# Router gate of an attention and low-rank-expert layer: operand forms of four small VectorE instructions and the place of one cast

## The diff under test

The sum of logits and router bias reads the logits in PSUM and comes before the copy of PSUM to `hs`, which shrinks from 118 to 112 columns. The sum of the two gates and the sum with 1e-6 times the denominator become `tensor_scalar` with a column as the scalar. The cast of the two indices moves from the end of `gate_a` to the start of `gate_b`.

```diff
             def evict(pa, tok):
-                ev = P.op("V", lambda v: v.tensor_copy(hs[s][:, 0:NA], pa[:, 0:NA]), tok)
-                g_, i_ = gt[s], gi[s]
-                t0 = P.op("V", lambda v: v.tensor_tensor(lg[s][:, 0:6], hs[s][:, 112:118], rbias, ALU.add),
-                          ev, w_tok["lgpad"])
+                g_ = gt[s]
+                t0 = P.op("V", lambda v: v.tensor_tensor(lg[s][:, 0:6], pa[:, 112:118], rbias, ALU.add),
+                          tok, w_tok["lgpad"])
+                ev = P.op("V", lambda v: v.tensor_copy(hs[s][:, 0:112], pa[:, 0:112]))
                 t1 = P.op("V", lambda v: v.max(g_[:, 0:8], lg[s][:]), t0)
...
             m = P.op("V", lambda v: v.max(g_[:, 24:32], g_[:, 16:24]), hm_tok[n], w_tok["lgpad"])
-            a = P.op("V", lambda v: v.tensor_tensor(g_[:, 12:13], g_[:, 24:25], g_[:, 25:26], ALU.add), m)
+            a = P.op("V", lambda v: v.tensor_scalar(g_[:, 12:13], g_[:, 24:25], g_[:, 25:26], None, ALU.add), m)
             P.op("V", lambda v: v.max_index(i_[:], g_[:, 24:32], g_[:, 16:24]))
-            b = P.op("V", lambda v: v.scalar_tensor_tensor(g_[:, 13:14], g_[:, 9:10], 1e-6, g_[:, 12:13],
-                                                           ALU.mult, ALU.add), a)
-            P.op("V", lambda v: v.reciprocal(g_[:, 46:47], g_[:, 13:14]), b)
-            gate_mid[n] = P.op("V", lambda v: v.tensor_copy(g_[:, 14:16], i_[:, 0:2]))
+            b = P.op("V", lambda v: v.tensor_scalar(g_[:, 13:14], g_[:, 9:10], 1e-6, g_[:, 12:13],
+                                                    ALU.mult, ALU.add), a)
+            gate_mid[n] = P.op("V", lambda v: v.reciprocal(g_[:, 46:47], g_[:, 13:14]), b)
             done_at(("ga", n))
 
         def gate_b(n):
 
             s = n % 2
-            g_ = gt[s]
+            g_, i_ = gt[s], gi[s]
+            c = P.op("V", lambda v: v.tensor_copy(g_[:, 14:16], i_[:, 0:2]), gate_mid[n])
             P.op("V", lambda v: v.tensor_scalar(g_[:, 32:38], iota, g_[:, 14:15], g_[:, 24:25],
-                                                ALU.is_equal, ALU.mult), gate_mid[n])
+                                                ALU.is_equal, ALU.mult), c)
```

## What the kernel has to compute

```python
x = x + _layernorm(attn(_layernorm(x), Wq, bq, Wk, bk, Wv, bv, Wl, bl, Wo, bo))   # 16 heads of 64
x = x + _layernorm(ffn(_layernorm(x), ...))
# ffn, for E = 6 experts of rank R = 16, K = 2:
base_out = jnp.einsum('bsi,oi->bso', x, base_W) + base_b
shared_out = jnp.einsum('bsr,or->bso', jnp.einsum('bsi,ri->bsr', x, shared_A), shared_B)
logits = jnp.einsum('bsi,ei->bse', x, router_W) + router_b
gate = jax.nn.softmax(logits, axis=-1)
topk_w, topk_i = jax.lax.top_k(gate, K)
sparse_w = jnp.sum(jax.nn.one_hot(topk_i, E) * topk_w[..., None], axis=-2)
sparse_w = sparse_w / (jnp.sum(sparse_w, axis=-1, keepdims=True) + 1e-06)
h = jnp.einsum('bsi,eri->bser', x, routed_A)
routed_outs = jnp.einsum('bser,eor->bseo', h, routed_B)
out = base_out + shared_out + jnp.einsum('bseo,bse->bso', routed_outs, sparse_w)
```

## Baseline

| | before |
|---|---|
| profiled execution, its own time | 1412.82 us |
| span of the slowest core in the profile | 1411.3 us |
| TensorE busy | 1317.9 us (93%) |
| ScalarE busy | 1042.0 us (74%) |
| VectorE busy | 705.3 us (50%) |
| GpSimd busy | 433.5 us (31%) |
| 750 to 1340 us: TensorE, ScalarE, VectorE, GpSimd busy | 551.75, 476.40, 403.25, 326.82 us |
| 1340 to 1411.3 us: the same | 43.52, 23.60, 44.59, 25.06 us |
| cast of the indices (L896), 32 times: shortest, median, longest | 149, 546, 2332 ns |
| first one-hot (L903), 32 times: shortest, median, longest | 276, 282, 2100 ns |
| logit sum (L870), 32 times: shortest, median, longest | 165, 227, 2156 ns |
| sum of the two gates (L891), 32 times: shortest, median, longest | 158, 160, 2045 ns |

### Its profile

How to read it: one execution, slowest core, us unless ns; L and a number is a source line. 1 busy time by engine, 2 the same in 40 slices (tenths; PEclk the granted TensorE clock), 3 DMA queues, 4 the chain that set the end, 5 groups by cost and what they waited for, 6 DMA issues and landing times.

```text
span 1411.3 us, 43965 instructions; the slowest of 8 cores (1407.9 to 1411.3 us)
## 1 busy us (share of the span) xinstructions
PE 1317.9 (93%) x17392; PEld 818.0 (58%) x17392; DVE 705.3 (50%) x1679; ACT 1042.0 (74%) x1138; POOL 433.5 (31%) x598
## 2 busy tenths in 40 slices
PE   6899999999999999999998999989999999998883
PEld 2456666666666666665555655555555555555551
DVE  0562434323332323232335676677777667667665
ACT  0367777777777777777777888878888888887651
POOL 5220101000010100000004555555556555465633
PEclk9999999999999999999999999999999999999997
DMA  9950112202020110123852212321222221222011
GB/s 131 232 162 6 54 30 73 64 17 59 15 62 19 47 43 26 25 78 92 113 114 64 77 59 72 121 71 60 77 78 82 91 77 45 86 69 86 23 62 45
DMA packets 67129, 98.90 MB, mean 70 GB/s; under 512 B 30208, under 2 KB 43904, under 8 KB 66416
## 3 DMA queue, kind: packets, MB, share of 16 engines
q1 hardware_dynamic: 56944, 83.03, 19.5%
q0 software_dynamic: 9984, 13.06, 6.8%
HBM read 76.56 MB, written 32.57 MB: 77 GB/s over the span
## 4 chain that ended last, share of the span: by engine, by line
PE 76%; DVE 7%; issue 5%; ACT 5%; DMA 3%; POOL 2%; DVEq 0%; SPq 0%; POOLq 0%; ACTq 0%
PE fb L379 34%; PE sc L1122 17%; PE av L1154 15%; ACT p_sb L1139 4%; PE fb L431 4%; DMA wvT_sb<-wvT 2%; DVE gt L896 1%; PE sc L379 1%; DVE x L812 1%; PE fb L853 1%; DMA xst<-x 1%; PE fb L776 1%; PE sc L1124 1%; POOL wl_sb L67 1%; PE fb L324 1%
## 5 line engine op out<-in xcount | busy, mean ns | idle before, releaser
L1139 ACT ACTIVATE p_sb<-sc 128x1024 bf16<-128x1024 f32 x1024 | 991.0, 1021 | 261.3 <-PE sc L1124 258.2
L1154 PEld LDWEIGHTS av<-v_sb,p_sb 128*128 128x128 bf16 x8192 | 320.8, 97 | 97.1 <-issue 2.3
L1122 PE MATMUL sc<-q_sb,k_sb 64*128 64x256 bf16 (+1 forms) x2176 | 330.6, 265 | 16.0 <-ACT p_sb L1139 14.5
L1154 PE MATMUL av<-v_sb,p_sb 128*128 128x65 bf16 x8192 | 340.1, 193 | 0.5 <-issue 0.5
L1124 PE MATMUL sc<-q_sb,k_sb 64*128 64x256 bf16 (+1 forms) x2176 | 332.8, 266 | 0.0
L1122 PEld LDWEIGHTS sc<-q_sb,k_sb 64*128 64x128 bf16 x2176 | 149.6, 94 | 82.8 <-issue 46.8
L266 POOL TENSOR_SCALAR rsa<-sta 128x1 f32<-128x1 f32 x32 | 7.3, 227 | 523.9 <-DVE sta L261 357.4
L1124 PEld LDWEIGHTS sc<-q_sb,k_sb 64*128 64x128 bf16 x2176 | 146.3, 94 | 0.0
L379 PE MATMUL fb<-wo_sb,ut 128*128 128x512 bf16 x496 | 136.1, 381 | 4.9 <-DVE gt L890 3.3
L379 PE MATMUL fb<-bw_sb,x3fm 128*128 128x512 bf16 x480 | 135.6, 383 | 1.0 <-DVE x3fm L251 0.9
L379 PE MATMUL fb<-xfm,wq_sb 128*128 128x512 bf16 x512 | 129.5, 381 | 0.0
(11 more groups left out here) (172 smaller groups left out, 1478.5 us busy)
## 6 DMA issues: line engine op xcount, KB each, us to landing
xst<-x SPq DMA_DIRECT2D x64, 512.0 KB, 5.2
out<-y_sb SPq DMA_DIRECT2D x31, 512.0 KB, 3.1
urow<-u_scr SPq DMA_DIRECT2D x30, 256.0 KB, 5.2
u_scr<-u SPq DMA_DIRECT2D x64, 64.0 KB, 2.1
q_scr<-kq SPq DMA_DIRECT2D x32, 128.0 KB, 2.5
q_sb<-q_scr SPq DMA_DIRECT2D x4, 1024.0 KB, 8.3
u_scr<-u_sb SPq DMA_DIRECT2D x7, 512.0 KB, 3.6
wkT_sb<-wkT POOLq DMA_DIRECT2D x8, 256.0 KB, 11.6
```

The lines of the kernel that those rows point to most:

```text
L1122: t.matmul(sc[slot][:, ci * w:(ci + 1) * w], k_sb[0:64, j, c * 128:(c + 1) * 128], qa[0:64], start=True, stop=True, tile_position=(0, 0))
L1139: exp_tok[g] = P.op("S", lambda a: a.activation(ps[:], sc[slot][:], AF.Exp, bias=-SHIFT, scale=1.0), tok, av_tok.get(g - 4))
L1154: r = t.matmul(av[u % 2][:, o:o + 65], ps[:, p0:p0 + 128], v_sb[:, j, c * 130 + h * 65:c * 130 + (h + 1) * 65], start=(s == 0 and h == 0 a ...
```

## Forecast, written ahead of the run

In the second half TensorE is busy 551.75 of 590 us, so only its idle time can be won: 8 to 9 us at the first transpose, 1 at the end, 0 to 2 from the logit sum, about 10, to 1401 us, range 1393 to 1408.

## Measured

The kernel now needs 0.76% less time.

The changed kernel takes 1400.72 us, the kernel before in the same comparison 1410.92 us (medians of six runs each), so 10.2 us less. The ratio is 0.9924, 95% interval 0.9911 to 0.9938; two runs of the changed kernel, with a lower granted clock on one die, are left out of it. The profiled execution took 1400.14 us (span 1398.6 us).

A forecast was written before the change was run, and what follows sets the result against it.

The forecast's parts named there:

- most of the 11.3 us should go: Transpose at L853 waiting for the first L812 eviction: moving the cast behind that eviction removes most of its 11.3 us.
- of the 7.4 us at the second eviction little should go: Transpose waiting for the second L812 eviction: little of 7.4 us goes, as the gate's second half gets longer by a cast.
- 8 to 9 us from the wait of that transpose: First transpose, which waits for the L812 eviction: gain of 8 to 9 us, the largest term of the sum.
- one us at the end: Last tile: the column sum no longer waits 1.9 us, the cast behind meets the same GpSimd addition; about 1 us kept.
- 0 to 2 us for the logit sum: Logit sum in the router's gate, 494 ns against 165, 10.5 us of stretch: its new form gains 0 to 2 us.
- the new forms do not stretch: Logit sum and column sums on VectorE: expected not to stretch, like L873 at 154 ns and sums with a PSUM operand.
- the one cause of the late eviction: Two-index cast ahead of the first L812 eviction: 888 ns on average against 149 at best, 23.6 us of stretch in 32.
- Its example: Cast at 903.30 us, ending 904.31 just after GpSimd's 1.19 us normalization; the eviction behind it starts only at 904.21.
- The way to slower: Cast meets GpSimd's 2.36 us addition in most tiles; the 7.4 us wait grows by 14 or more; 1415 us, slower 0.06.

## Review

### Why the prediction was right

The main cause of the gain: before, GpSimd's operations on SBUF held up small VectorE instructions that stand ahead of the first output-projection eviction, and a transpose on TensorE waited 11.3 us in all for that eviction. The change lets that part of the gate run unheld; the wait is 0 afterwards on all eight cores, and the time fell by 10.2 us (ratio 0.9924). That the holding is the cause is shown by two kernels that differ in one cast. With all new forms and the two-column cast back at its old place the time is 1403.04 us, and 4 casts of over 2 us are each followed by a wait. With the same cast at the same place as two casts of one column, which take 134 and 144 ns each, no such wait is left and the time is 1396.4 us, against 1411.08 for the kernel before.

- *Forecast that most of the 11.3 us should go: right.* All of it went, on each of the eight cores (11.0 to 11.9 us before, none after).
- *Forecast that of the 7.4 us at the second eviction little should go: right in size, not in sign.* That wait rose to 9.2 us in the kernel whose second half of the gate got longer by the cast. With the single-column casts in the first half it was 7.5 us.
- *Forecast of 8 to 9 us from the wait of that transpose: well sized.* The two waits gave 11.3 - 1.8 = 9.5 us; the time from the first to the last transpose of the normalized rows, the one that waited, fell by 9.2 us in the median of the eight cores (638.8 to 629.6), by 10.2 us in the profiled pair.
- *Forecast of one us at the end: right in size, in part by luck.* The stretch behind the last of these transposes fell by 1.2 us in the median of the cores (21.3 to 20.1). As forecast, the column sum of the last tile's gate is no longer held and the cast soon behind it is (0.95 us), but that shortened the gate, from its first maximum to the gated product, by only 0.4 us in the median. Another 0.4 us come since the logits no longer wait for a copy, and some 0.4 us since the copy of the last transposed rows starts earlier on VectorE; these two had not been forecast, and none of the three was tested alone. In the profiled pair the stretch fell by 2.4 us, because in that core of the changed kernel, as in two others, this copy came 0.33 us after the last transpose started; on the other five it came 0.95 to 1.25 us after, and before 0.95 to 1.59.
- *Forecast of 0 to 2 us for the logit sum: right.* Alone it gave 1410.19 us, ratio 0.9992 with 1 inside its interval, although 10.5 us of stretch left VectorE with it. No wait of TensorE hung on it.
- *Forecast that the new forms do not stretch: right.* The sum with PSUM as one operand took at most 166 ns, the one-column sums at most 215 ns, in 32 tiles.
- *The prediction took the cast for the one cause of the late eviction, and that was wrong.* It put the whole gain at that transpose down to moving the cast. The cast moved alone does empty the wait and gives 1403.6 us (7.5 us less). But the column and logit forms alone, the cast left in place, take the wait from 11.3 to 4.9 us and give 1403.04 us (8.0 less); the parts sum to 15.5 us, the whole to 10.2. The two collisions are chained: a column sum held until one GpSimd operation ends (0.90 us) puts the cast right behind the start of the next (2.33 us). Taking away either link frees most of the wait, so they overlap. The sum came out right because the cast is the last link, and moving it is enough.
- *Its example was a harmless one.* To show the late eviction the prediction used a cast of 1.01 us, whose eviction started 0.05 us after the matmuls that it waits for, so it was hardly late. Only the casts of over 2 us were followed by a wait of TensorE, 9 of 32.
- *The way to slower, a cast held in its new place in most tiles: did not happen.* The cast was held in 7 of 32 tiles, 9.4 - 32 x 0.152 = 4.5 us in all, longest 1.34 us. In the others it starts outside GpSimd's operations of over 1 us; in 23 of the 32 it stands right behind the copy of the transposed rows.
- *Stretch is not time.* Of the cast, logit sum and two column sums 44 us of stretch were to be had (28.4, 15.8, 11.8 and 8.5 us of busy time less 32 times the shortest of each) and some 4.5 are left; a quarter of what went became time.

The Trainium skill's "VectorE: DVE Perf Modes", section "What auto-detection actually checks", says that a one-source instruction in SBUF takes the two-port mode when its outermost non-unit dimension is even or equal on both sides. The trace agrees for two and six columns (casts held up to 2.3 us, one-hots up to 2.4 us). On a single column, where no dimension is above one, the section is silent; the casts and `tensor_scalar` sums of one column took 132 to 215 ns in every tile, so they were not held.

### What to carry to other kernels

Look in the trace for small VectorE instructions whose longest is many times their shortest, and lay them beside GpSimd's timeline. If they stand ahead of a PSUM eviction that TensorE waits for, give them a form that wasn't held here before moving them: a sum with one operand in PSUM, or a cast or `tensor_scalar` of a single column (not a sum of two SBUF columns, which was held). The unheld form at the old place gave 14.7 us, the moved cast with the new sums 10.2. Price such a change by the wait of the engine at the end of the chain, not by the stretch.

### What was not expected

The kernel with the single-column casts is 4.3 us faster than the change (1396.4 against 1400.72 us, timed in two comparisons; the intervals of the ratios just overlap, 0.9877 to 0.9917 and 0.9911 to 0.9938). Some 1.8 us are the wait at the second eviction (9.2 against 7.3 to 7.5). In the profiled cores most of the rest lies between the last two transposes of attention outputs, 41.6 us against 38.3, but these are nearly the widest and the narrowest of their executions; the medians of the eight cores are 40.6 and 39.8. In these two cores TensorE's granted clock differs. In the changed kernel it is 0.60 in the mean of a pause from 1347 to 1353 us and 0.50, the lower of its two levels, from 1353 to 1357; in the other kernel it stays at 1.00 during and after a pause at the same place:

```profile
1347.00:1353.00 6.00, 3.33 (x40) 2.29 (x38) 4.93 (x9) 2.87 (x4) 3.85 (x4) 0.60 0.14 55
1353.00:1357.00 4.00, 4.00 (x31) 2.39 (x28) 0.81 (x5) 0.00 (x0) 0.00 (x0) 0.50 0.53 184
```

Those rows are of the changed kernel: window, its length, busy us (instructions) of TensorE, its weight loads, VectorE, ScalarE and GpSimd, granted clock, DMA share and GB/s. In the kernel with the single casts:

```profile
1344.00:1350.00 6.00, 2.48 (x51) 1.91 (x47) 5.03 (x12) 3.43 (x4) 4.36 (x4) 1.00 0.05 18
1350.00:1354.00 4.00, 3.94 (x52) 2.45 (x51) 1.97 (x8) 1.33 (x2) 0.00 (x0) 1.00 0.68 241
```

Why the clock fell in the one pause and not in the other stays open. Over all cores the mean clock of the 46 us around it overlaps (0.87 to 0.96 against 0.93 to 0.97), so how much of the 4.3 us is clock is not settled.
